# Causal attention: where the router rows are turned, and the order of work inside a step

## The edit

The router rows are turned into columns 256 to 383 of `ps_o` and no longer into `ps_T`. On TensorE they are turned directly behind the turned outputs, the next tile's rows directly behind them, ahead of the turned probabilities; q, k and v are projected before the product with v and no longer after it. ScalarE's copies and GpSimd's low part of the router rows are put in an order to match. The logits of tiles 0 to 2 are made together at the end of step 9, each in columns of its own, and are copied by one instruction; those of tiles 0 and 1 were made early in steps 8 and 9.

```diff
--- before.py
+++ after.py
@@ -268,7 +268,7 @@
     ps_T, ps_qkv, ps_o, ps_out = banks[0:4]
     ps_s, ps_pT = banks[4:6], banks[6:8]
     o_ps = ps_o[:, 0:8 * 18].rearrange("p (c w) -> p c w", w=18)
-    logits_ps = ps_qkv[:, 0:E]
+    z2_ps = ps_o[:, 2 * P:3 * P]
 
     PIECES = ((0, 1), (1, 3), (3, NT))
     x_in, context_in = [m.sem(f"x_in{k}") for k in range(3)], [m.sem(f"context_in{k}") for k in range(3)]
@@ -401,8 +401,6 @@
                 dve.bn_aggr(mean_var2[:, kt, :], stats2[:, b, :]).then_inc(norm2_steps, 1)
                 dve.wait_ge(norm2_steps, 3 * t + 2)
                 dve.tensor_scalar(var_eps2[:, b, :], mean_var2[:, kt, 1:2], EPS, None, ALU.add).then_inc(norm2_steps, 1)
-            if live(s, 8, LOGITS_LATER):
-                copy_logits(dve, s - 8)
             if s == 3:
                 c.count_vector(dve)
             if live(s, 4):
@@ -446,13 +444,15 @@
                 dve.tensor_scalar(z2[:, kt, :], xres[:, t, :], mean_var2[:, kt, 0:1], rstd2[:, kt, :],
                                   ALU.subtract, ALU.mult).then_inc(z2_done, 1)
             if live(s, 7) and s - 7 >= LOGITS_LATER:
-                copy_logits(dve, s - 7)
+                first = 0 if s - 7 == LOGITS_LATER else s - 7
+                copy_logits(dve, first, s - 6)
             if live(s, 3 + POOL_PARTS, EXPERT_PARTS - POOL_PARTS - 1):
                 late_low(dve, s - 3)
 
-    def copy_logits(dve, t):
-        dve.wait_ge(logits_made, t + 1)
-        dve.tensor_copy(logits[:, t, :], logits_ps).then_inc(logits_copied, 1)
+    def copy_logits(dve, first, last):
+        dve.wait_ge(logits_made, last)
+        dve.tensor_copy(logits[:, first:last, :].rearrange("p t e -> p (t e)"),
+                        ps_qkv[:, first * E:last * E]).then_inc(logits_copied, last - first)
 
     def context_vector(dve, t):
 
@@ -484,11 +484,6 @@
                     ALU.mult).then_inc(k_widened, 1)
             if live(s, 3, POOL_PARTS):
                 low(pool, s - 3)
-            if live(s, 7):
-                t, kt = s - 7, (s - 7) % UN
-                pool.wait_ge(high_done, t + 1)
-                pool.tensor_tensor(z_rows[:, t, D:2 * D], z2[:, kt, :], z_rows[:, t, 0:D],
-                                   ALU.subtract).then_inc(low_done, 1)
             if live(s, 0):
                 t, b = s, s % 2
                 pool.wait_ge(norm_steps, 3 * (t + 1))
@@ -498,6 +493,11 @@
                 pool.wait_ge(norm2_steps, 3 * (t + 1))
                 pool.tensor_tensor(rstd2[:, kt, :], var_eps2[:, b, :], c.half_pow[:, 0:1],
                                    ALU.pow).then_inc(rstd2_done, 1)
+            if live(s, 7):
+                t, kt = s - 7, (s - 7) % UN
+                pool.wait_ge(high_done, t + 1)
+                pool.tensor_tensor(z_rows[:, t, D:2 * D], z2[:, kt, :], z_rows[:, t, 0:D],
+                                   ALU.subtract).then_inc(low_done, 1)
             if s == 0:
                 pool.wait_ge(z_done, 1)
                 c.routing_constants(pool)
@@ -514,20 +514,12 @@
                 if t >= 2:
                     act.wait_ge(out_made, t - 1)
                 act.copy(oT[:, b, :], ps_out[:, 0:P]).then_inc(oT_copied, 1)
-            if live(s, 4):
-                t, b = s - 4, s % 2
-                for g in range(2):
-                    act.wait_ge(probs_turned, 2 * t + g + 1)
-                    if t >= 2 and g == 0:
-                        act.wait_ge(pv_done, t - 1)
-                    act.copy(probsT[:, b, 4 * g:4 * g + 4, :].rearrange("p c n -> p (c n)"),
-                             ps_pT[g][:]).then_inc(probsT_copied, 1)
             if live(s, 7):
                 t, kt = s - 7, (s - 7) % UN
                 act.wait_ge(z2_turned, t + 1)
                 if t >= UN:
                     act.wait_ge(logits_made, t - UN + 1)
-                act.copy(zT[:, kt, :], ps_T[:, 2 * P:3 * P]).then_inc(z2_copied, 1)
+                act.copy(zT[:, kt, :], z2_ps).then_inc(z2_copied, 1)
                 act.copy(z_rows[:, t, 0:D], z2[:, kt, :]).then_inc(high_done, 1)
             if live(s, 1):
                 t, b = s - 1, (s - 1) % 2
@@ -537,6 +529,14 @@
                 act.copy(xT[:, b, :], ps_T[:, 0:P]).then_inc(xc_copied, 1)
                 act.copy(cT[:, b], ps_T[:, P:2 * P].rearrange("p (q o n) -> p q o n", q=2, o=1)
                          .broadcast_to([P, 2, 2, S])).then_inc(xc_copied, 1)
+            if live(s, 4):
+                t, b = s - 4, s % 2
+                for g in range(2):
+                    act.wait_ge(probs_turned, 2 * t + g + 1)
+                    if t >= 2 and g == 0:
+                        act.wait_ge(pv_done, t - 1)
+                    act.copy(probsT[:, b, 4 * g:4 * g + 4, :].rearrange("p c n -> p (c n)"),
+                             ps_pT[g][:]).then_inc(probsT_copied, 1)
             if live(s, 3):
                 t, b = s - 3, (s - 3) % 2
                 act.wait_ge(below_done, 2 * (t + 1))
@@ -601,8 +601,23 @@
                 else:
                     pe.wait_ge(c.counts_copied, 3)
                 pe.transpose(ps_out[:, 0:P], o[:, b, :], c.ident[:]).then_inc(o_turned, 1)
-            if live(s, 8, LOGITS_LATER):
-                make_logits(pe, s - 8, min(s - 1, NT))
+            if live(s, 7):
+                t, kt = s - 7, (s - 7) % UN
+                pe.wait_ge(z2_done, t + 1)
+                pe.wait_ge(o_done, min(s - 4, NT))
+                if t >= 1:
+                    pe.wait_ge(z2_copied, t)
+                pe.transpose(z2_ps, z2[:, kt, :], c.ident[:]).then_inc(z2_turned, 1)
+            if live(s, 1):
+                t, b = s - 1, (s - 1) % 2
+                pe.wait_ge(z_done, t + 1)
+                if t >= 1:
+                    pe.wait_ge(xc_copied, 2 * t)
+                pe.transpose(ps_T[:, 0:P], z[:, b, :], c.ident[:])
+                arrived(pe, context_in, t)
+                pe.transpose(ps_T[:, P:2 * P], ctx_rows[:, t, :], c.ident[:]).then_inc(xc_turned, 1)
+                if t < 2:
+                    c.warm_tensor(pe, ps_pT[0], 2)
             if live(s, 4):
                 t, b = s - 4, s % 2
                 pe.wait_ge(probs_done, t + 1)
@@ -614,25 +629,6 @@
                         mm = pe.transpose(ps_pT[g][:, j * P:(j + 1) * P],
                                           probs[:, b, h:h + 2, :].rearrange("p h n -> p (h n)"), c.ident[:])
                     mm.then_inc(probs_turned, 1)
-            if live(s, 7):
-                t, kt = s - 7, (s - 7) % UN
-                pe.wait_ge(z2_done, t + 1)
-                pe.wait_ge(xc_copied, 2 * min(s - 1, NT))
-                if t >= 1:
-                    pe.wait_ge(z2_copied, t)
-                pe.transpose(ps_T[:, 2 * P:3 * P], z2[:, kt, :], c.ident[:]).then_inc(z2_turned, 1)
-            if live(s, 1):
-                t, b = s - 1, (s - 1) % 2
-                pe.wait_ge(z_done, t + 1)
-                if t >= 1:
-                    pe.wait_ge(xc_copied, 2 * t)
-                if live(s, 7):
-                    pe.wait_ge(z2_copied, s - 6)
-                pe.transpose(ps_T[:, 0:P], z[:, b, :], c.ident[:])
-                arrived(pe, context_in, t)
-                pe.transpose(ps_T[:, P:2 * P], ctx_rows[:, t, :], c.ident[:]).then_inc(xc_turned, 1)
-                if t < 2:
-                    c.warm_tensor(pe, ps_pT[0], 2)
             if live(s, 5):
                 t, b = s - 5, (s - 5) % 2
                 pe.wait_ge(oT_copied, t + 1)
@@ -641,19 +637,6 @@
                     pe.wait_ge(b_out_done, 7)
                     pe.wait_ge(c.three_made, 4)
                 pe.matmul(ps_out[:, P:2 * P], c.three[:], b_rows[:], start=False, stop=True).then_inc(out_made, 1)
-            if live(s, 4):
-
-                t, b, kt = s - 4, s % 2, (s - 4) % UN
-                pe.wait_ge(probsT_copied, 2 * (t + 1))
-                pe.wait_ge(v_copied, 2 * (t + 1))
-                if t >= 1:
-                    pe.wait_ge(o_done, t)
-                for j in range(8):
-                    for q in range(2):
-                        mm = pe.matmul(ps_o[q * S:(q + 1) * S, 18 * j:18 * j + 18],
-                                       probsT[:, b, j, q * S:(q + 1) * S],
-                                       v_wide[:, kt, q, j, :], start=True, stop=True)
-                mm.then_inc(pv_done, 1)
             if live(s, 1):
                 t, b = s - 1, (s - 1) % 2
                 if t == 0:
@@ -662,8 +645,6 @@
                 if t >= 1:
                     pe.wait_ge(qk_copied, 2 * t)
                     pe.wait_ge(v_copied, 2 * t)
-                if live(s, 8):
-                    pe.wait_ge(logits_copied, s - 7)
                 pe.matmul(ps_qkv[:, P:2 * P], wkT, cT[:, b, :, 0, :], start=True, stop=True)
                 pe.matmul(ps_qkv[:, 0:P], wqT, xT[:, b, :], start=True, stop=True)
                 for q in range(2):
@@ -671,17 +652,34 @@
                     out = ps_qkv[:, (2 + q) * P:(3 + q) * P]
```

(37 more changed lines are left out.)

## What the kernel has to compute

```python
x = x + tanh(g_xattn[0]) * causal_attention(layernorm(x), ctx, ctx)   # 16 heads of 8, causal softmax over 64 keys
x = x + tanh(g_ffn[0])   * mixture_of_experts(layernorm(x))           # logits = z @ gate_w.T, top 2 of 8 experts
x = x + tanh(g_xattn[1]) * perceiver_attention(ctx, layernorm(x))     # 16 heads of 64
x = x + tanh(g_ffn[1])   * ternary_ffn(x)
```

## The kernel as it stood

| | before |
|---|---|
| time, median of 3 runs | 383.8 us |
| the profiled execution: its time / span of its slowest core | 385.27 us / 383.5 us |
| TensorE busy, whole span | 311.7 us (81%) |
| VectorE / ScalarE / GpSimd busy | 281.8 / 247.2 / 198.3 us |
| TensorE busy from 40 to 60 us | 17.39 of 20 us, granted clock 0.92 |
| TensorE busy from 60 to 80 us | 15.73 of 20 us, granted clock 0.77 |
| step 7 / step 8 of the attention stage, start to start | 6.52 us / 6.85 us |

### Its profile

How to read it: one execution, slowest core, us unless ns; L and a number is a source line. 1 busy time by engine, 2 the same in 40 slices (tenths; PEclk the granted TensorE clock), 3 DMA queues, 4 the chain that set the end, 5 groups by cost and what they waited for, 6 DMA issues and landing times.

```text
span 383.5 us, 9576 instructions; the slowest of 8 cores (375.2 to 383.5 us)
## 1 busy us (share of the span) xinstructions
PE 311.7 (81%) x3352; PEld 223.9 (58%) x3352; DVE 281.8 (73%) x707; ACT 247.2 (64%) x661; POOL 198.3 (52%) x231
## 2 busy tenths in 40 slices
PE   6387978821799999887679999999999999987642
PEld 2165665710477777634447668777777777765511
DVE  4449775588589777644576878889999997967663
ACT  3265776734256666303678989797989899886232
POOL 5374887411546330026866585777777665621130
PEclk9869798855599999999998999999999999999965
DMA  5632123357122255000000000000000000000000
GB/s 133 193 94 87 53 61 96 103 163 192 41 44 56 56 43 51 27 22 14 15 2 16 2 16 2 15 4 15 2 9 16 3 9 3 2 7 3 9 7 21
DMA packets 12514, 16.35 MB, mean 43 GB/s; under 512 B 1986, under 2 KB 9540, under 8 KB 12468
## 3 DMA queue, kind: packets, MB, share of 16 engines
q1 hardware_dynamic: 10004, 12.66, 11.4%
q0 software_dynamic: 1248, 2.56, 4.6%
q10 hardware_dynamic: 1216, 0.53, 0.6%
HBM read 13.19 MB, written 2.56 MB: 41 GB/s over the span
## 4 chain that ended last, share of the span: by engine, by line
PE 42%; DVE 22%; ACT 12%; issue 12%; DMA 6%; POOL 5%; ACTq 0%; DVEq 0%; POOLq 0%
ACT probs L1170 4%; PE bank L912 4%; PE bank L913 4%; PE bank L914 4%; DVE perceiver_square_sums L1278 4%; DMA attention_raw<-split_w 3%; PE bank L940 3%; DVE perceiver_qk_n L1262 3%; PE bank L1365 2%; PE bank L1300 2%; DVE perceiver_neg_peak L1214 2%; POOL perceiver_rnorm L1139 2%; PE bank L1406 2%; PE bank L591 2%; PE bank L1288 2%
## 5 line engine op out<-in xcount | busy, mean ns | idle before, releaser
L1139 POOL TENSOR_TENSOR perceiver_rnorm<-perceiver_square_sums,half_pow 128x8 f32<-128x8 f32 x48 | 81.5, 1707 | 27.2 <-DVE perceiver_square_sums L1278 26.7
L1170 ACT ACTIVATE probs<-bank,perceiver_neg_peak 128x128 f32<-128x128 f32 x128 | 45.2, 366 | 4.8 <-DVE perceiver_neg_peak L1214 4.4
L1288 PE MATMUL bank<-w_h,perceiver_z_h 128*128 128x256 bf16 (+1 forms) x144 | 41.4, 288 | 1.7 <-DVE oT L1222 1.3
L892 POOL DMA_INDIRECT experts_rows_blk<-z_out,row_of x23 | 22.9, 994 | 38.3 <-PE bank L922 20.8
L1278 DVE TENSOR_REDUCE perceiver_square_sums<-perceiver_squares 128x8 f32<-128x512 f32 x48 | 31.4, 680 | 13.5 <-ACT perceiver_squares L1196 13.5
L1289 PE MATMUL bank<-w_l,perceiver_z_h 128*128 128x256 bf16 (+1 forms) x144 | 41.1, 286 | 0.0
L1290 PE MATMUL bank<-w_h,perceiver_z_l 128*128 128x256 bf16 (+1 forms) x144 | 41.1, 285 | 0.0
L1262 DVE SCALAR_TENSOR_TENSOR perceiver_qk_n<-perceiver_rnorm,bank 128x512 f32<-128x512 f32 x48 | 32.0, 682 | 10.4 <-POOL perceiver_rnorm L1139 10.4
L1196 ACT ACTIVATE perceiver_squares<-bank 128x512 f32<-128x512 f32 x48 | 27.9, 618 | 2.2 <-PE bank L1290 1.8
L1121 POOL DMA_INDIRECT perceiver_expert_y<-sorted_y,slot x16 | 15.9, 993 | 24.8 <-DMA sorted_y<-experts_rows_blk 21.2
L1170 ACT ACTIVATION_READ_ACCUMULATOR probs<-bank,perceiver_neg_peak 128x1 f32 x128 | 26.2, 205 | 0.0
(11 more groups left out here) (267 smaller groups left out, 912.9 us busy)
## 6 DMA issues: line engine op xcount, KB each, us to landing
attention_raw<-split_w SPq DMA_DIRECT2D x16, 480.0 KB, 4.1
sorted_y<-experts_rows_blk SPq DMA_DIRECT2D x23, 64.0 KB
ternary_raw<-tern_w SPq DMA_DIRECT2D x1, 768.0 KB, 6.5
z_out<-z_rows SPq DMA_DIRECT2D x8, 64.0 KB, 2.2
perceiver_w_out<-perc_out SPq DMA_DIRECT2D x1, 512.0 KB
out<-xres SPq DMA_DIRECT2D x8, 64.0 KB, 1.5
experts_rows_blk<-z_out,row_of POOLq DMA_INDIRECT x23
ctx_rows<-ctx ACTq DMA_DIRECT2D x1, 320.0 KB, 8.3
```

The lines of the kernel that those rows point to most:

```text
L1139: pool.tensor_tensor(rnorm[:, b], square_sums[:, b], c.half_pow[:, 0:8], ALU.pow).then_inc(rnorm_done, 1)
L1170: act.activation(probs[:, b, u], scores[:, u // 2, u % 2, :], ACT.Exp, bias=neg_peak[:, b, u:u + 1], accum_out=sums[:, b, u:u + 1]).then_i ...
L1288: pe.matmul(out, s_h, w_h[:, cols], start=True, stop=False)
```

## Timing with the edit

Slower: a run takes 1.4% more time than it did.

The kernel became slower: 388.66 us (median of 5 runs) against 383.54 us (median of 5 runs of the kernel before, beside it). The ratio is 1.0139, with a 95% interval from 1.0113 to 1.0165, so 4.3 to 6.3 us were lost.

A forecast was written before the change was run, and what follows sets the result against it. The prediction took the attention stage, where four kinds of work overlap, to be bound by TensorE. Its terms, 3.3 - 0.8 - 0.3 - 0.4 = 1.8 us gained, gave a forecast of 382.0 us, range 379.5 to 384.4 us.

The forecast's parts named there:

- Four waits go, 3.3 us at most: Attention stage, TensorE: moved router rows and joined logits remove waits of 1.26, 1.06, 0.30 and 0.66 us, 3.3 at most.
- What the stage gains reaches the end: Routing and the gather follow directly upon the last logits, so the attention stage's gain should reach the kernel's end.
- VectorE and GpSimd nearly full, so 0.8 us less: Attention stage: both become nearly as full as TensorE; two first steps shrink some 0.9 us each, about 0.8 less in all.
- Probabilities copied later, 0.3 us: Later attention steps: probabilities, copied after the router rows, may hold the product with v for some tenths; 0.3 us off.
- The later product costs 0.3 to 0.5 us: Attention steps: VectorE's quotient waits 1.1 us longer for the product; 0.3 to 0.5 us lost where VectorE carries the chain.
- The strongest way to the other side, 386 us: Three early steps: VectorE delayed 1.1 us each, plus later probability copies, eats the gain; about 386 us; slower by over 0.5%: 0.11.

## Looking back

### Why the prediction was wrong

**Main cause of the measured outcome.** q, k and v were put ahead of the product with v. VectorE's two normalizations of a step, which come behind the product, now start while GpSimd's widened k (1.90 us) or low weights (2.00 us) run, and are held until that instruction ends: on the slowest core 1.27 and 2.04 us in place of 0.34 us each, over the stage 12.0 us per core in place of 5.8 us. TensorE stands still for 2.4 us behind them, as the router rows are now the next thing that it turns, and on seven of eight cores it then gets the lower clock: 0.50 for 3.3 us on the slowest core, worth 1.6 us in that step. With GpSimd made to wait for the normalizations, and TensorE's whole new order kept, steps 7 and 8 fell from 17.1 to 10.5 us and the kernel from 388.7 to 381.7 us. The Trainium skill, "SBUF — State Buffer", section "Who interferes with whom", says that VectorE and GpSimd share a pair of SBUF ports, and that a `tensor_scalar` in its two-port mode and a GpSimd instruction exclude each other for a whole instruction, whoever comes first. The trace agrees on the exclusion: the normalization that began at 47.37 us, 0.04 us behind the low weights, ended at 49.41 us, 0.08 us behind them. The mode itself no row shows.

**Four waits go, 3.3 us at most.** The prediction counted 1.26 + 1.06 + 0.30 + 0.66 us of TensorE's idle time in steps 7 to 9 as what the moved bank and the joined logits remove. That was right, and shown once GpSimd waited for the normalizations: steps 7 to 9 of core 0 took 15.65 us against 18.94 us before, 3.3 us less. The mean of the 8 cores fell by more (steps 4 to 9: 37.6 against 41.3 us), but it also contains the lower clock that three cores of the kernel before had around step 7. The gain holds for the changes together only; with the product put back ahead of q, k and v, the wait of 1.26 us came back as one of 1.24 us for the probabilities.

**What the stage gains reaches the end.** Right, for a loss as for a gain: from routing's start to the end the cores took 301.3 us before, 301.7 us after and 301.9 us with GpSimd made to wait.

**VectorE and GpSimd nearly full, so 0.8 us less.** Too careful: with GpSimd made to wait, steps 7 and 8 took 4.93 and 5.47 us on core 0 against 6.52 and 6.85 us before, 1.6 and 1.4 us less where 0.9 us each was forecast. Nearly full was right for GpSimd (busy for 5.40 of 5.40 us in step 8 of that kernel's slowest core), and its work still fitted in.

**Probabilities copied later, 0.3 us.** The prediction took 0.3 us off because ScalarE now copies the probabilities behind the router rows. That was about right. In step 9, the first with no next rows to turn, the product with v waits longer for them (core 0 before, and the slowest core after):

```profile
61.80 1.11 PE L653 MATMUL bank<-attention_v_wide,attention_probsT 128*64 128x18 f32 x32 [0.41 <-ACT attention_probsT L523]
```

```profile
65.92 1.11 PE L666 MATMUL bank<-attention_v_wide,attention_probsT 128*64 128x18 f32 x32 [0.79 <-ACT attention_probsT L538]
```

Over the cores this wait is 0.34 to 0.42 us before and 0.45 to 0.80 us after. It is part of why step 9 hardly shrank (5.65 to 5.52 us on average) although its wait of 0.66 us for the logits is gone.

**The later product costs 0.3 to 0.5 us.** This is the step that failed. The prediction saw that the product with v ends 1.1 us later for VectorE and took it for a plain delay, priced with unchanged durations. As a delay it costs little, as the kernel in which GpSimd waits shows: there the product with v is as late, and steps 4 to 6 took 21.8 us against 21.6 before, steps 7 to 9 15.8 against 19.7. What it did was to move two instructions from a gap of GpSimd into its work, where they were held up. For this the prediction had no term; in place of 0.4 us it cost 7.0 us, the distance of the changed kernel (388.66 us) from the one in which GpSimd waits (381.7 us). That this 381.7 us lies beside the forecast 382.0 us does not confirm the forecast: it belongs to another kernel, with a wait that the change does not have, and its interval against the kernel before runs from 0.978 to 0.9998. The trace of the kernel before held both sides: the normalizations ended at 45.05 us and the widened k began at 45.73 us, a margin of 0.68 us, less than the 1.1 us by which the prediction itself moved the first. It also held the sign of a collision that was there already. Of two casts of the output bias's parts that stand behind each other, the first took 0.22 us and the second, which began 0.13 us behind a widened k, 1.85 us (core 0 before; the second takes 0.22 us when nothing is in its way):

```profile
30.02 1.90 POOL L481 TENSOR_TENSOR attention_k_wide<-attention_kT,head_mask 128x1024 f32<-128x1024 f32 x1 [1.78 <-ACT attention_qT L555]
...
30.15 1.85 DVE L67 CAST attention_b_middle<-attention_b_rest 32x128 bf16<-32x128 f32 x1
```

**The strongest way to the other side, 386 us.** This rival had the later product delay VectorE and eat all that was gained. The right edit and the right engine, with the wrong mechanism: a sum of delays, without a longer instruction in it. It came out 2.7 us short, and the chance of 0.11 for a loss of over 0.5% was too small.

### What to carry to other kernels

Before an instruction of VectorE is moved in time, look at what GpSimd does at the new place, and take the margin between the two from the trace. If both then overlap, the price here was not the delay but the rest of GpSimd's instruction, and behind it the lower clock of a TensorE that had stood still. Look for one instruction with one shape and two durations (0.34 and 2.04 us here): the longer one held a wait, though the profile counts it as busy. Where both must run in one step, a semaphore that lets the short instructions of VectorE go first can pay: in the kernel in which GpSimd waited, the widened k ended at 46.49 us and TensorE read it only from 48.31 us on.

### What the runs showed of the hardware

Not every instruction of VectorE is held up beside GpSimd's work. Beside the low weights (from 46.44 to 48.45 us in the kernel with the added wait) the subtraction from the scores (L377, one input in PSUM) took its 0.69 us and the residual (L386, one input in PSUM) its 0.34 us. A subtraction with both inputs in SBUF is held, and so is the cast behind it; the timeline of core 0 after the change, in step 4:

```profile
27.98 1.90 POOL L481 TENSOR_TENSOR attention_k_wide<-attention_kT,head_mask 128x1024 f32<-128x1024 f32 x1 [0.78 <-ACT attention_qT L555]
...
28.08 1.94 DVE L64 TENSOR_TENSOR attention_b_rest<-attention_b_all,attention_b_rows 128x128 f32<-128x128 f32 x1
...
30.05 1.90 DVE L66 CAST attention_b_rows<-attention_b_rest 32x128 bf16<-32x128 f32 x1
31.99 0.22 DVE L67 CAST attention_b_middle<-attention_b_rest 32x128 bf16<-32x128 f32 x1
```

L64 and L66 take 0.29 and 0.22 us on core 7 of the same execution, where GpSimd is idle at that time. The Trainium skill, "SBUF — State Buffer", section "Who interferes with whom", names both kinds as ones that can collide with GpSimd, a `tensor_tensor` with two SBUF inputs (against a GpSimd instruction that reads SBUF) and a cast. The trace agrees for both.

Whether the collision happens is decided by a few tenths of a microsecond: in one execution of the changed kernel seven cores took 11.0 to 14.8 us for the normalizations and one took 8.5 us. That one took 12.0 us for steps 7 and 8, the others 16.6 to 19.3. (At the end it was 10 us ahead of the next, but it had also begun step 4 earlier, at 15.18 us against 16.91 to 22.66.) Since the slowest core counts, a collision that spares one core in eight is paid in full.
